# Transposing the attention probabilities with DMAs instead of TensorE

**Profiler page.** The page is one execution under the profiler, slowest core; times in us unless marked ns, Lnnn a source line. Parts: engine busy times, 40 slices in busy tenths (PEclk is TensorE's granted clock), DMA queues, the critical chain, the costliest instruction groups (busy, mean ns, idle before and its releaser), DMA issues.

```text
span 3729.4 us, 58459 instructions; the slowest of 8 cores (3699.0 to 3729.4 us)
## 1 busy us (share of the span) xinstructions
PE 3405.3 (91%) x20396; PEld 1765.3 (47%) x20396; DVE 2560.1 (69%) x5586; ACT 1291.8 (35%) x1693; POOL 20.9 (1%) x40
## 2 busy tenths in 40 slices
PE   6999988888887777689899999999999999999996
PEld 3766654554444444434444444444444444444442
DVE  1443468998888888734576766666677777776666
ACT  1111158999898878622210000000001111110113
POOL 0000000000000000000000000000000000000000
PEclk9999989999999999989999999999999999999998
DMA  9532211111111643456511111131222322211114
GB/s 166 107 63 60 48 28 19 23 24 25 25 27 33 90 64 57 57 167 183 175 54 40 38 38 39 40 82 60 77 65 94 97 82 96 82 51 40 60 38 161
DMA packets 147838, 258.79 MB, mean 69 GB/s; under 512 B 68576, under 2 KB 78816, under 8 KB 137696
## 3 DMA queue, kind: packets, MB, share of 16 engines
q1 hardware_dynamic: 139680, 217.29, 22.0%
q0 software_dynamic: 7872, 37.75, 6.6%
HBM read 229.70 MB, written 63.05 MB: 78 GB/s over the span
## 4 chain that ended last, share of the span: by engine, by line
PE 77%; issue 7%; ACT 7%; DVE 5%; DMA 3%; SPq 0%; DVEq 0%; ACTq 0%; POOL 0%; POOLq 0%
PE ps L474 33%; PE ps L489 15%; PE ps L439 6%; PE ps L342 6%; PE ps L395 4%; PE ps L373 3%; ACT PTs L550 3%; ACT Pbig L529 3%; PE ps L337 3%; PE ps L333 3%; PE ps L410 3%; DVE Sbig L725 1%; DMA rd<-rr 1%; DVE Ost L698 1%; DMA wk<-wk_in 1%
## 5 line engine op out<-in xcount | busy, mean ns | idle before, releaser
L474 PE MATMUL ps<-x2T,dec 128*128 128x512 bf16 x5632 | 1218.1, 379 | 12.4 <-DVE dec L801 9.6
L474 PEld LDWEIGHTS ps<-x2T,dec 128*128 128x128 bf16 x5632 | 551.4, 98 | 678.4 <-issue 15.8
L489 PE MATMUL ps<-dec,hT 128*128 128x512 bf16 x2656 | 576.8, 379 | 8.6 <-DVE hT L886 3.2
L725 DVE TENSOR_SCALAR_CACHE_REDUCE Sbig<-ps 128x1024 f32<-128x1024 f32 (+3 forms) x464 | 503.8, 1106 | 69.6 <-PE ps L373 58.0
L373 PE MATMUL ps<-K,Qt 128*128 128x512 bf16 (+2 forms) x1264 | 386.7, 371 | 104.0 <-DVE Ssml L725 53.7
L529 ACT ACTIVATE Pbig<-Sbig,mneg 128x2048 bf16<-128x2048 f32 (+7 forms) x256 | 428.5, 1674 | 60.4 <-DVE mneg L744 59.3
L622 ACT ACTIVATE sil<-ps 128x512 f32<-128x512 f32 x176 | 95.8, 595 | 967.1 <-PE ps L474 950.1
L489 PEld LDWEIGHTS ps<-dec,hT 128*128 128x128 bf16 x2656 | 259.2, 98 | 326.2 <-issue 18.3
L550 ACT ACTIVATE PTs<-ps 128x1024 bf16<-128x1024 bf16 (+1 forms) x378 | 362.9, 971 | 14.1 <-PE ps L395 12.3
L789 DVE TENSOR_SCALAR dec<-X 128x512 uint16<-128x512 uint16 x792 | 182.7, 286 | 265.3 <-PE ps L489 174.0
L410 PE MATMUL ps<-PTs,V 128*128 128x512 bf16 x1148 | 353.8, 386 | 1.1 <-DVE Ost L698 1.1
(11 more groups left out here) (91 smaller groups left out, 2520.7 us busy)
## 6 DMA issues: line engine op xcount, KB each, us to landing
X<-units_in SPq DMA_DIRECT2D x264, 256.0 KB, 2.6
Rsb<-rd SPq DMA_DIRECT2D x64, 256.0 KB, 5.3
xres<-xres_in SPq DMA_DIRECT2D x16, 1024.0 KB, 10.5
x2d<-r SPq DMA_DIRECT2D x16, 1024.0 KB, 6.2
xs<-x_in POOLq DMA_DIRECT2D x7, 2048.0 KB, 19.6
wq<-wq_in POOLq DMA_DIRECT2D x4, 2048.0 KB, 83.3
qd<-Qst SPq DMA_DIRECT2D x64, 128.0 KB, 1.9
Qt<-qd SPq DMA_DIRECT2D x16, 512.0 KB, 7.7
```

Of the source, the lines that this page charges most:

```text
L474: ins = te.matmul(bank(4 * (m % 2) + 2 * up + half), wt[:, n, 128 * b:128 * b + 128], x2T[:, 4 * n + b, 512 * half:512 * half + 512], star ...
L489: ins = te.matmul(bank(tt), hT[:, 11 * n + b, 128 * tt:128 * tt + 128], wt[:, n, :], start=(b == 0 and n == 0), stop=(b == 10 and n == 3))
L725: v.tensor_scalar(S_row(s)[:, 1024 * e:1024 * e + wid], sbuf2(n)[:, :wid], -SCALE, None, ALU.mult, ALU.min, accum_out=mm[:, s % 4, e:e + 1 ...
```

**Old kernel.**

- Time before: 4070.4 us, median of 3 runs (3808.82 to 4147.28)
- The profiled execution's own time, its span: 3731.3 us, 3729.4 us
- PE, DVE, ACT busy over the span: 91%, 69%, 35%
- 500 to 1600 us: PE, DVE, ACT busy: 867.78, 936.94, 943.03 us
- TensorE's transposes L395, from `Pbig` and `Psml`: 257.0 and 104.8 us, matmuls of 220 and 225 ns
- Scaling of the results on VectorE, L698: 66.3 us
- HBM bounce of the sums, `Rsb`, issue to landing: 5.3 us
- SyncE's queue (q1): bytes, share of 16 engines: 217.29 MB, 22.0%

**Computes.**

```python
q, k, v = x @ Wq.T, x @ Wk.T, x @ Wv.T            # 4 sequences, 4096 x 2048; 16 heads, 4 KV heads of 128
q, k = rope(q), rope(k)
scores = einsum('bhqd,bhkd->bhqk', q, k) * DH ** -0.5
scores = where(iq >= ik - 128, scores, -inf)      # causal, and 128 keys ahead
out = einsum('bhqk,bhkd->bhqd', softmax(scores), v)
x = layernorm(x + out @ Wo.T)
h = silu(x @ Wgate.T) * (x @ Wup.T)               # 4-bit weights with scales, inner size 5632
y = h @ Wdown.T
x = layernorm(x + y / rms(y))
```

**Modification.** P is transposed row by row by a DMA from SBUF to SBUF, issued by SyncE, into a tile `T_unit` that holds a unit's four heads; TensorE reads that tile as the moving operand. The transposes on TensorE, their PSUM buffers and the copies on VectorE and ScalarE are gone. Exp is one instruction per row. Scores get a third PSUM buffer, P has 3 buffers instead of 8, and the products with V come in rows 7 to 9 after the start of their unit. SyncE's queue carries only the transposes in this stage; queries, masks, sums, results and Wo go through GpSimd's queue, and the sums are written to HBM head by head, so that `Rsb` is read in the order of PSUM.

```diff
-for _s in range(NROW + 9):
+for _s in range(NROW + 10):
     q = [("Q", c) for c in range(U_CH[_s // 4])] if _s < NROW else []
-    if _s >= 5:
-        u, quarter = divmod(_s - 5, 4)
+    if _s >= 7:
+        u, third = divmod(_s - 7, 4)
+        if u < NU and third < 3:
...
-    rd = nc.dram_tensor("rd", [NU, 128, 4], F32, kind="Internal").ap()
+    rd = nc.dram_tensor("rd", [NU, 4, 128], F32, kind="Internal").ap()
...
-    Pbig = [sb(f"Pbig{b}", 96 + 8 * b, [128, 4096], BF16) for b in range(8)]
+    Pbig = [sb(f"Pbig{b}", 96 + 8 * b, [128, 4096], BF16) for b in range(3)]
+    Tbig = [sb(f"Tbig{b}", kb, [128, 4, 32, 128], BF16) for b, kb in enumerate((120, 169))]
...
         def sbuf2(k):
-            return ps[:, 1024 * (k % 2):1024 * (k % 2) + 1024]
+            return ps[:, 1024 * (k % 3):1024 * (k % 3) + 1024]
...
-                        for b in range(b0, min(b0 + 2, U_BLK[u])):
-                            for hh in range(4):
-                                ins = te.transpose(
-                                    pt(e)[:, 512 * (b - b0) + 128 * hh:
-                                          512 * (b - b0) + 128 * hh + 128],
-                                    P_row(4 * u + hh)[:, 128 * b:128 * b + 128], ident[:])
-                        ins.then_inc(tT, 1)
...
+                            for h in range(4):
+                                te.wait_ge(dPT[h], 16 * (u + 1))
...
-                                            PTs[e % 4][:, b - b0, :],
+                                            T_unit(u)[:, :, b, :],
...
+            for s in range(NROW):
                 u, hh = divmod(s, 4)
+                n = 128 * U_BLK[u]
+                sc.wait_ge(vM, s + 1)
+                if s >= 3:
+                    sc.wait_ge(dPT[(s - 3) % 4], 16 * ((s - 3) // 4 + 1))
...
+                sc.activation(P_row(s)[:, :n], S_row(s)[:, :n], AF.Exp,
+                              bias=mneg[:, s % 4:s % 4 + 1], scale=-1.0,
+                              accum_out=lp[:, u % 2, hh:hh + 1]).then_inc(aE, 1)
...
-                    elif kind == "T" and on_dve(e):
-                        v.wait_ge(tT, e + 1)
-                        if e >= 4:
-                            v.wait_ge(tAV, e - 3)
-                        w = 512 * min(2, U_BLK[PAIR_UNIT[e]] - 2 * (e - PAIR0[PAIR_UNIT[e]]))
-                        v.tensor_copy(PTs[e % 4][:].rearrange("p a b -> p (a b)")[:, :w],
-                                      pt(e)[:, :w]).then_inc(vEv, 1)
...
+            for u in range(NU):
+                k, g = divmod(u, 4)
+                gp.wait_ge(vRc, u + 1)
+                gp.dma_start(out=rd[u].rearrange("h q -> q h"), in_=rr[:, u % 2, :],
+                             allow_slow_non_contiguous=True).then_inc(dRw[u % 2], 16)
+                gp.wait_ge(dRw[u % 2], 16 * (u // 2 + 1))
...
+                gp.dma_start(out=Rsb[u % 2][:],
+                             in_=rd[u].unsqueeze(0).broadcast_to([128, 4, 128])
+                             ).then_inc(dRr[u % 2], 16)
...
+            for s in range(NROW):
+                u, hh = divmod(s, 4)
+                n = U_BLK[u]
+                sy.wait_ge(aE, s + 1)
+                if hh == 0 and u >= 2:
+                    sy.wait_ge(tAV, PAIR0[u - 1])
+                sy.dma_start_transpose(out=T_unit(u)[:, hh, :n, :], in_=P_row(s)[:, :128 * n]
+                                       ).then_inc(dPT[hh], 16)
```

More of the change, by code:

```diff
@@ L68 @@
 PAIR_UNIT = [u for u in range(NU) for _ in range(U_PAIR[u])]
[L71 to L84, removed]
 PLAN = []
-for _s in range(NROW + 9):
+for _s in range(NROW + 10):
     q = [("Q", c) for c in range(U_CH[_s // 4])] if _s < NROW else []
     p = []
-    if _s >= 5:
-        u, quarter = divmod(_s - 5, 4)
[L95 to L98, removed]
+    if _s >= 7:
+        u, third = divmod(_s - 7, 4)
+        if u < NU and third < 3:
+            a = U_PAIR[u] * third // 3
+            b = U_PAIR[u] * (third + 1) // 3
+            p = [("A", PAIR0[u] + x) for x in range(a, b)]
     m = sorted([((i + 0.45) / len(q), e) for i, e in enumerate(q)]
                + [((i + 0.5) / len(p), e) for i, e in enumerate(p)], key=lambda z: z[0])
[L101 to L108, removed]
+    PLAN.append([e for _, e in m])
 NSEQ = 264
@@ L157, in build_program @@
     Sbig = [sb(f"Sbig{b}", 64 + 16 * b, [128, 4096], F32) for b in range(2)]
-    Pbig = [sb(f"Pbig{b}", 96 + 8 * b, [128, 4096], BF16) for b in range(8)]
+    Pbig = [sb(f"Pbig{b}", 96 + 8 * b, [128, 4096], BF16) for b in range(3)]
+    Tbig = [sb(f"Tbig{b}", kb, [128, 4, 32, 128], BF16) for b, kb in enumerate((120, 169))]
     Ssml = [sb(f"Ssml{b}", 64 + 8.5 * b, [128, 2176], F32) for b in range(2)]
-    Psml = [sb(f"Psml{b}", 81 + 4.25 * b, [128, 2176], BF16) for b in range(8)]
+    Psml = [sb(f"Psml{b}", 81 + 4.25 * b, [128, 2176], BF16) for b in range(3)]
+    Tsml = [sb(f"Tsml{b}", kb, [128, 4, 17, 128], BF16) for b, kb in enumerate((94, 169))]
     Qt = [sb(f"Qt{b}", 160 + 4 * b, [128, NH, 128], BF16) for b in range(2)]
[L162 to L167, removed]
+    mask = [sb(f"mask{b}", 168 + 0.5 * b, [128, 2, 128], BF16) for b in range(2)]
+    Ost = [sb(f"Ost{b}", 152 + 4 * b, [128, NH, 128], BF16) for b in range(2)]
+    Rsb = [sb(f"Rsb{b}", 201 + 2 * b, [128, 4, 128], F32) for b in range(2)]
+    WO_KB = [112 + 4 * x for x in range(10)] + [20, 24, 28] + [52, 56, 60]
     wo = [sb(f"wo{h}", WO_KB[h], [128, D], BF16) for h in range(NH)]
-    On = [sb(f"On{b}", kb, [128, NH, 128], BF16) for b, kb in enumerate((196, 200, 192))]
+    On = [sb(f"On{b}", kb, [128, NH, 128], BF16) for b, kb in enumerate((196, 192, 200))]
     xres = [sb(f"xres{b}", 8 * b, [128, D], F32) for b in range(2)]
@@ L195, in build_program @@
     mneg = sb("mneg", 206.5625, [128, 4], F32)
-    lp = sb("lp", 206.625, [128, 2, 4, 2], F32)
-    lsum = sb("lsum", 206.6875, [128, 2, 4], F32)
+    lp = sb("lp", 206.625, [128, 2, 4], F32)
     rr = sb("rr", 206.75, [128, 2, 4], F32)
@@ L234, in build_program @@
     dOs = [sem("dOsA"), sem("dOsB")]
[L235 to L238, removed]
+    dPT = [sem(f"dPT{h}") for h in range(4)]
+    tQK, tAV = sem("tQK"), sem("tAV")
+    vS, vM, vRc, vO = sem("vS"), sem("vM"), sem("vRc"), sem("vO")
+    aE = sem("aE")
     dWo = [sem(f"dWo{h}") for h in range(NH)]
@@ L277, in P_row, with T_unit @@
     def P_row(s):
-        return (Pbig if s < 128 else Psml)[s % 8]
+        return (Pbig if s < 128 else Psml)[s % 3]
+    def T_unit(u):
+        return (Tbig if u < 32 else Tsml)[u % 2]
     EPI = {140 + 9 * j: j for j in range(8)}
@@ L296, in sbuf2 @@
         def sbuf2(k):
-            return ps[:, 1024 * (k % 2):1024 * (k % 2) + 1024]
-        def pt(g):
-            return bf(bank(4 + g % 2))
+            return ps[:, 1024 * (k % 3):1024 * (k % 3) + 1024]
         @blk.tensor
@@ L353, in _ @@
             te.wait_ge(vR, NROPE)
-            for s in range(NROW + 9):
+            for s in range(NROW + 10):
                 for kind, e in PLAN[s]:
@@ L362, in _ @@
                             te.wait_ge(dMk[k % 2], 16 * (k // 2 + 1))
-                        if n >= 2:
-                            te.wait_ge(vS, n - 1)
+                        if n >= 3:
+                            te.wait_ge(vS, n - 2)
                         b1 = min(8 * e + 8, U_BLK[u])
@@ L382, in _ @@
                         ins.then_inc(tQK, 1)
-                    elif kind == "T":
+                    else:
                         u = PAIR_UNIT[e]
                         if e == PAIR0[u]:
[L386 to L392, removed]
-                        for b in range(b0, min(b0 + 2, U_BLK[u])):
-                            for hh in range(4):
-                                ins = te.transpose(
-                                    pt(e)[:, 512 * (b - b0) + 128 * hh:
-                                          512 * (b - b0) + 128 * hh + 128],
-                                    P_row(4 * u + hh)[:, 128 * b:128 * b + 128], ident[:])
-                        ins.then_inc(tT, 1)
[L400 to L407, removed]
+                            for h in range(4):
+                                te.wait_ge(dPT[h], 16 * (u + 1))
+                            if u >= 2:
+                                te.wait_ge(vO, u - 1)
                         b0 = 2 * (e - PAIR0[u])
@@ L516, in _ @@
                     sc.activation(qtmp[q % 2][:], bank(j % 4), AF.Copy).then_inc(aA, 1)
-            def exp_piece(s, x):
+            for s in range(NROW):
                 u, hh = divmod(s, 4)
[L520 to L546, removed]
-                    if e >= 4:
-                        sc.wait_ge(tAV, e - 3)
-                    w = 512 * min(2, U_BLK[PAIR_UNIT[e]] - 2 * (e - PAIR0[PAIR_UNIT[e]]))
[L550 to L553, removed]
+                n = 128 * U_BLK[u]
@@ new lines, in _ @@
+                sc.wait_ge(vM, s + 1)
+                if s >= 3:
+                    sc.wait_ge(dPT[(s - 3) % 4], 16 * ((s - 3) // 4 + 1))
```

(95 more changed lines are left out.)

**After the run.** Change in run time: +27.4%.

The changed kernel took 4944.25 us in the median of 4 runs (4747.58 to 5158.66), the kernel before 3939.61 us in the runs beside it (3741.17 to 4147.28). The medians mix in executions in which a die ran at a lower clock; without those the ratio is 1.274, with a 95% interval of 1.2704 to 1.2776. It is slower by 27%.

A forecast was written before the change was run, and what follows sets the result against it. VectorE was taken to bound attention: about 790 us of work left plus waits for scores, about 915 us instead of about 1,080, with the DMA transposes hidden. 4,070 us less 165 gave 3,905 us, range 3,580 to 4,500.

The forecast's parts named there:

- Row sums and queries on GpSimd's queue have several rows of slack and should cost nothing.: In attention, moving the sums' and queries' transfers to GpSimd's queue was put at no cost, given several rows of slack.
- The rival forecast: In attention, transposes at only 100 GB/s make one queue set the stage, about 1,500 us; kernel near 4,490 us.
- the slower side: The whole kernel becoming slower by over 2%, given a chance of 0.43.
- The 165 us of gain: The attention stage was to shrink from about 1,080 to about 915 us, a gain of about 165 us.
- near 800 us: DMA time for 150 MB of transposes in attention, taken between about 570 and 1,000 us, hidden behind VectorE.
- VectorE's 790 us: VectorE's work left in attention: 937 us busy less 148.8 us of P^T evictions, about 790 us.
- one rate for all rows: In attention, all 150 MB of transposes were priced together, near 800 us, with no separate term for short rows.
- two rows of slack, some 7 us: In attention, P's three buffers were to leave each transposing transfer two rows of slack, some 7 us.
- not the reverse: In attention, TensorE was said to wait for evictions, not evictions for TensorE, so its transposes were only partly on the path.

**Why the prediction was wrong.**

**Main cause of the outcome: the row sums written in 4-byte pieces.** The change turned the write of each unit's sums from 128 pieces of 16 bytes into 512 pieces of 4 bytes. With that alone put back, and the transposes left on the DMA engines, the kernel took 3771.62 us, 1.0058 of the kernel before (interval 0.9973 to 1.0142) instead of 1.274. (The read of the sums and the layout of `Rsb` follow the write in both runs.) With that alone put into the kernel before, which transposes on TensorE, it took 4419.63 us in the median, 4298.18 at its best against 3732.63. Such a write takes 20.5 us to land in the changed kernel, 4.2 with 16-byte pieces. The Trainium skill, "DMA: Bandwidth & Descriptors", section "Specifications", gives 512 bytes as the least transfer for line rate and says that below it the DMA engine reads, modifies and writes. The runs agree that smaller is worse: the same 2 KB went from 4.2 to 20.5 us; they do not show by which mechanism.

**The step that failed: "Row sums and queries on GpSimd's queue have several rows of slack and should cost nothing."** A row is one query head of a 128-row query tile; a unit is four rows, and its sums go out in one write. The step looked only at who waits for the sums. VectorE needs them about four rows later, and in the long rows (19 to 32 blocks of 128 keys) that was enough: it waited once, for 5.4 us. In the short rows (3 to 17 blocks) it was not: VectorE waited for them 24 times, 200 us. And the write holds the other transfers of the core too: in two stretches of 12 and 18 us the engines moved 0 and 2 GB/s, and a transpose of a 3-block row on SyncE's queue landed within half a microsecond of the write on GpSimd's; with 16-byte pieces the median landing of a transpose fell from 19.7 to 8.0 us in long rows and from 16.5 to 5.8 in short ones. Through P's three buffers and the wait for the transposed tile, the stall reaches ScalarE (1,274 us of waiting for transposes) and TensorE (1,056 us). The count fits, as an estimate: 64 units at about 16 us more for a write (20.5 less 4.2) are 1,040 us, and attention grew by 987 us, from 1,078 to 2,065 between its first and last score eviction. How the loss in the short rows divides between the held transposes and VectorE's own wait for the sums isn't separated.

**The rival forecast, that a transposing transfer moves only 100 GB/s and the kernel ends near 4,490 us: the right side, by the wrong mechanism.** From 500 to 1600 us the engines did move 109 GB/s, at a DMA share of 1.24 (the share adds up the packets' times and can pass 1), which looks like that very case; later the rate fell to 94 and 52 GB/s. It was no property of transposing: with the sums mended, that is, written in 16-byte pieces again and all transposes left on the DMA engines, the traffic ran at 173 GB/s from 500 to 1600 us. The chance of 0.43 for the slower side thus rested on a cause that was not at work.

**The 165 us of gain were not there either.** The prediction put the transposes at near 800 us and let them hide behind VectorE's 790 us. For the long rows that is refuted. With the sums mended the DMA engines stayed at a share of 1.04 from 500 to 1600 us, and VectorE was busy for 787 of those 1,100 us, as forecast (790), but spread over as long a stage as before. With only half of each row's blocks transposed (the products use each twice, so half of P is left out), the long rows became about 110 us shorter (90 against a run beside it on the same chip) and the kernel came to 0.9719 of the one before; VectorE then waited for scores hardly at all in the long rows, 4.9 us instead of 93.3. The size of near 800 us was not far off: at 173 to 198 GB/s the 150 MB are 760 to 870 us, an estimate that leaves out the other traffic. What failed is the overlap.

**Short rows: a term that the sum did not have.** It had one rate for all rows. Measured with the sums mended, the long rows gained 55 us (670 between first and last eviction, 725 before) and the short ones lost 94 (448 against 354). The prediction gave a transfer two rows of slack, some 7 us. A short row's transpose takes 5.8 us from issue to landing in the median, while before a short row went by in 354/128 = 2.8 us, so two of them are 5.5 us. ScalarE waited 188 us for buffers of P in the short rows, and the chain of waits there is to 64% transposes being issued or in flight. Halving the bytes brought the short rows only to 407 us, with a median landing of 5.1. So most of this time does not go with the bytes; which part of it is the issue (at least 1.16 us on SyncE), the transfer or the 16-byte writes and broadcasts in between, no run here separates. Loading Wo over 16 units instead of at once left them at 446.5 us, so that burst is not the reason.

**What held:** VectorE's busy time, 787 us against 790, and its evictions of scores at 1,219 ns. With the sums mended, TensorE's matmuls are 16% of the chain of waits in the long rows, 35% before, and ScalarE 4% instead of 28%; 75% are transposes. The reading that TensorE waits for evictions and "not the reverse" was too simple: VectorE's rows before show some 97 us of idle time that TensorE ended. The contiguous broadcast brought the scaling of results on VectorE from 1,070 to 691 ns, as the kernel before with that layout shows. That saves 64 x 0.38 = 24 us of VectorE and was paid for with about 1,000 us.

**What to carry to other kernels.**

Count the pieces of every DMA that a change reorders, not only its bytes: 2 KB in 512 pieces of 4 bytes took 15 to 20 us to land, the transpose of a long row (0.6 to 1 MB) 8.0 once they were gone. A transfer with slack of its own can still stall the queues beside it, so when landing times grow on two queues at once, look at the smallest transfers in flight too. Before work moves to the DMA engines, price short transfers by their landing time against the period of the loop that waits for them, and long ones against all traffic of the stage. When a loss does not scale with the bytes moved, as here between long and short rows, look for a fixed cost per unit.

**What was unexpected of the hardware.**

- A write of 2 KB on GpSimd's queue coincides with 12 to 18 us in which the whole core's DMA traffic is at 0 to 2 GB/s; for 16 us of them a single packet is on record, so the time is not spent moving bytes. Whether the number of pieces, their 4 bytes or their neighbouring places in HBM do it was not separated.
- A transpose from SBUF to SBUF goes in pieces of 256 bytes (SyncE's queue, which carries transposes alone, had 124,251 packets for 31.56 MB from 700 to 1000 us of the changed kernel), and the DMA share was over 1 at 173 to 198 GB/s: with the sums mended, the stretch from 700 to 850 us reads share and GB/s as follows, the last two numbers.

```profile
700.00:850.00 150.00, 106.91 (x466) 42.46 (x466) 124.63 (x255) 93.43 (x53) 9.28 (x16) 0.89 1.10 198
```

The Trainium skill, "DMA: Bandwidth & Descriptors", section "Latency and other measured facts", puts DMA transposes at 261 GB/s, measured on one kernel whose middle dimension is not contiguous, and at about 350 to 400 in the contiguous case. No stretch of the tables above reaches that; the highest is the 198.

- The granted clock of TensorE went with its stalls: in the stall from 2480 to 2492 us, with TensorE idle, it is 0.50, the 1.2 GHz level; from 500 to 1600 us it is 0.96 before, 0.80 with the sums mended and 0.69 in the changed kernel:

```profile
500.00:1600.00 1100.00, 472.94 (x1864) 181.61 (x1862) 521.47 (x1088) 387.88 (x245) 55.57 (x81) 0.69 1.24 109
```

Halving the transposes, which leaves TensorE's work as it was, brought it from 0.80 to 0.84 and shortened the stage, so here the clock followed the waits. How much time the lower clock costs in turn, no run here separates.
